# Scaling and adding rows on VectorE, in place of ScalarE and GpSimd, in one of two halves of a batch

**Profile.** The page is one execution under the profiler, slowest core; times in us unless marked ns, Lnnn a source line. Parts: engine busy times, 40 slices in busy tenths (PEclk is TensorE's granted clock), DMA queues, the critical chain, the costliest instruction groups (busy, mean ns, idle before and its releaser), DMA issues.

```text
span 797.1 us, 13227 instructions
## 1 busy us (share of the span) xinstructions
PE 755.3 (95%) x3654; PEld 562.5 (71%) x3654; DVE 611.4 (77%) x1587; ACT 571.0 (72%) x1245; POOL 241.7 (30%) x295
## 2 busy tenths in 40 slices
PE   7899999999999999999997889999799999999986
PEld 4666666767666657888545567667688888888875
DVE  2767777778787866777787978653898998999995
ACT  5968786877778684665863953561699998989884
POOL 0100000000000010000202652292448686878661
PEclk9999999999999999999998999999999999999998
DMA  8530110101000000000000000010000110110001
GB/s 300 212 106 1 54 54 0 53 0 53 0 26 26 1 0 1 0 0 1 0 1 0 0 2 1 1 53 28 28 1 13 51 45 14 53 39 27 14 28 39
DMA packets 22990, 26.44 MB, mean 33 GB/s; under 512 B 1184, under 2 KB 18848, under 8 KB 22944
## 3 DMA queue, kind: packets, MB, share of 16 engines
q1 hardware_dynamic: 22944, 25.90, 9.6%
HBM read 17.50 MB, written 4.19 MB: 27 GB/s over the span
## 4 chain that ended last, share of the span: by engine, by line
PE 35%; DVE 10%; ACT 8%; issue 7%; POOL 2%; DVEq 0%; ACTq 0%; POOLq 0%
PE psO L700 7%; PE psS L1135 7%; PE psS L1220 5%; PE psT L633 4%; PE psS L1166 3%; ACT H L1337 2%; ACT arena L1339 1%; DVE arena L822 1%; ACT arena L723 1%; PE psS L659 1%; PE psB L617 1%; PE psT L1145 1%; PE psS L700 1%; DVE arena L815 1%; ACT arena L781 1%
## 5 line engine op out<-in xcount | busy, mean ns | idle before, releaser
L700 PE MATMUL psO<-arena 128*128 128x256 f32 x480 | 115.2, 383 | 6.0 <-ACT arena L749 4.2
L351 PE MATMUL psO<-arena 128*128 128x512 f32 x256 | 120.2, 593 | 0.0
L464 ACT COPY arena<-psT 128x512 f32<-128x512 f32 x128 | 68.8, 590 | 54.8 <-PE psT L335 54.6
L700 PEld LDWEIGHTS psO<-arena 128*128 128x128 f32 x480 | 87.0, 190 | 21.9 <-issue 7.9
L996 POOL TENSOR_SCALAR negmax<-rowmax 128x1 f32<-128x1 f32 x64 | 12.8, 201 | 271.9 <-DVE rowmax L544 271.9
L723 ACT ACTIVATE arena<-arena,negmax 128x1024 f32<-128x1024 f32 x64 | 74.8, 1169 | 25.7 <-DVE negmax L822 25.5
L538 DVE SCALAR_TENSOR_TENSOR arena<-psS,G 128x1024 f32<-128x1024 f32 x64 | 77.8, 1216 | 18.8 <-PE psS L302 14.9
L822 DVE CUSTOM_DVE_ANT_0 arena<-arena,G 128x1024 f32<-128x1024 f32 x64 | 88.8, 1388 | 0.0
L544 DVE CUSTOM_DVE_ANT_0 arena<-psS,arena 128x1024 f32<-128x1024 f32 x64 | 78.4, 1225 | 11.2 <-DVE arena L538 8.6
L469 ACT ACTIVATE arena<-arena,negmax 128x1024 f32<-128x1024 f32 x64 | 74.5, 1164 | 1.7 <-POOL negmax L996 1.7
L633 PE MATMUL psT<-ident,arena 128*128 128x128 f32 x512 | 66.5, 273 | 4.6 <-ACT arena L781 3.0
(11 more groups left out here) (197 smaller groups left out, 1516.1 us busy)
## 6 DMA issues: line engine op xcount, KB each, us to landing
arena<-xt_dram SPq DMA_DIRECT2D x8, 512.0 KB, 4.5
X<-adj_dram SPq DMA_DIRECT2D x4, 1024.0 KB, 10.5
X<-adjt_dram SPq DMA_DIRECT2D x4, 1024.0 KB, 8.1
X<-x_dram SPq DMA_DIRECT2D x8, 512.0 KB, 3.7
arena<-X SPq DMA_DIRECT2D x8, 512.0 KB, 2.9
out_dram<-arena SPq DMA_DIRECT2D x15, 256.0 KB, 2.3
out_dram<-arena SPq DMA_DIRECT2D x2, 128.0 KB, 1.8
wl2S<-wl_dram SPq DMA_DIRECT2D x1, 192.0 KB, 9.2
```

Source lines behind the costliest of these rows:

```text
L351: mm = nc.tensor.matmul(psO[:], hN[:, q, m, 0:C], PT[:, hq, m, :], start=(m == 0), stop=(m == NT - 1))
L700: mm = nc.tensor.matmul(o, hN[:, q, m, 0:C], PT[:, pair // 2, m, pair % 2 * 2 * P:(pair % 2 + 1) * 2 * P], start=(m == 0), stop=(m == NT - 1))
```

**Timings so far.**

| kernel before | value |
|---|---|
| median of 3 runs | 797.74 us |
| the profiled execution, its own time | 798.84 us |
| its span in the profile | 797.1 us |
| mean granted TensorE clock | 0.993 |
| TensorE (matmul) busy, whole span | 755.3 us (95%) |
| VectorE busy | 611.4 us (77%) |
| ScalarE busy | 571.0 us (72%) |
| GpSimd busy | 241.7 us (30%) |
| window 682.2 to 709.7 (27.50 us, about one batch of the last layer): TensorE, VectorE, ScalarE, GpSimd busy | 27.06, 25.27, 24.58, 21.00 us |

**Computes.**

```python
Wh = jnp.einsum('bnf,fo->bno', h, W)
a1, a2 = (a[:Fout, 0], a[Fout:, 0])
s1 = Wh @ a1
s2 = Wh @ a2
e = s1[:, :, None] + s2[:, None, :]
e = jnp.where(e >= 0, e, ALPHA * e)
e = jnp.where(adj_matrix[None] == 0, -jnp.inf, e)
attention = jax.nn.softmax(e, axis=-1)
h_prime = jnp.einsum('bij,bjo->bio', attention, Wh)
...
x = _layernorm(x + _L3_gnn_ref(x, adj, L3_gnn_W, L3_gnn_a), axis=-1)
```

**Patch.** In the last layer, for the first half of each batch that is finished in the loop, VectorE runs `half_rows` (the helper that the first layer uses: one fused operation per tile, psB times 1/sum plus X, into Y) at its step 3, just ahead of the statistics. ScalarE's scaling at r = 0 and GpSimd's addition at r = 3 go. The second half stays as it was. y0_ok for the first half is now signalled by VectorE, and res_ok counts the second half alone.

```diff
-                    if k.prev and r in (0, 4) and k.index != B:
-                        rows(b - 1, r // 4)
+                    if k.prev and r == 4 and k.index != B:
+                        rows(b - 1, 1)
...
                     if k.prev and r in (3, 7):
                         h = r // 7
-                        dve.wait_ge(A["res_ok"], b * 2 - 1 + h)
+                        if h:
+                            dve.wait_ge(A["res_ok"], b)
+                        else:
+                            dve.wait_ge(A["back_done"], b * 2 - 1)
+                            dve.wait_ge(A["rs_ok"], b * 2 - 1)
+                            dve.wait_ge(A["out_ok"][0], b * 16)
+                            half_rows(dve, A, Y, b - 1, 0)
                         half_stats(dve, A, Y, b * 2 - 2 + h, h)
...
-                    if k.prev and r in (3, 7):
-                        h = r // 7
-                        pool.wait_ge(A3["y0_ok"], k.b * 2 - 1 + h)
+                    if k.prev and r == 7:
+                        pool.wait_ge(A3["y0_ok"], k.b * 2)
                         alone(pool)
-                        y = Y[:, h].rearrange("p t c -> p (t c)")
-                        nc.gpsimd.tensor_tensor(y, y, X2[:, bass.ds((k.b - 1) * N + h * HN, HN)],
+                        y = Y[:, 1].rearrange("p t c -> p (t c)")
+                        nc.gpsimd.tensor_tensor(y, y, X2[:, bass.ds((k.b - 1) * N + HN, HN)],
                                                 ALU.add).then_inc(A3["res_ok"], 1)
```

**Forecast.** TensorE was taken to bound the last layer's attention stage. A delay of 1.6 us staying in each of six batches, 9.6 us, and nothing elsewhere gave 807.4 us, between 802 and 812.5; slower 86%.

**Effect.** New time over old: 1.0215, so slower.

| | before | after |
|---|---|---|
| time, median | 797.89 us (4 runs, 796.74 to 798.89) | 815.21 us (4 runs, 813.75 to 817.2) |
| ratio to before | | 1.0215, 95% interval 1.0202 to 1.0227 |
| span of the profiled execution | 797.1 us | 812.5 us |
| mean granted TensorE clock | 0.993 | 0.982 |
| TensorE busy | 755.3 us (95%) | 757.8 us (93%) |

The last line is worked out from the starts of L709 (TensorE's transposes of the next input into psB) in batches 2 and 6: 625.84 and 735.31 us before, 628.20 and 748.91 after. The kernel is slower by 17.3 us, and the profiles differ by 15.4 us: 11.2 us in these four periods, 2.4 us ahead of them and 1.8 us behind them.

A forecast was written before the change was run, and what follows sets the result against it.

The forecast's parts named there:

- TensorE bounds this stage, and what matters is whether transfers arrive in time, not the load: Last layer's attention, window around one batch: TensorE busy 27.06 of 27.50 us, VectorE 25.27; timely transfers to TensorE matter.
- The rows come behind two passes, so TensorE's transposes wait for them: At VectorE's step 3: rows end at about 683.05, so TensorE's transposes into psB (L709) start 2.15 us later.
- Without GpSimd's addition beside it the masking pass loses 1.05 us: VectorE's masking pass, 2.29 us beside GpSimd's addition, would take about 1.2, giving VectorE back about 1.05 us.
- Of the delay 1.6 us stay in each batch, 6 x 1.6 = 9.6 us: Statistics-to-statistics loop: 1.9 us delay per batch, 1.6 expected to stay, in six batches with L709 behind changed rows: 9.6 us.
- 1.6 us stay because VectorE waits less for TensorE elsewhere: In each batch's loop: of 1.9 us delay 1.6 stay, as VectorE waits less for TensorE elsewhere.
- Outside those batches nothing: Outside the six batches where L709 stands behind the changed rows, no change in time was expected.

**Why the prediction was right about the direction and wrong about the size.**

The main cause of the outcome: TensorE may refill the bank psB only when the rows have been read out of it, and the change puts that reading behind two long passes of VectorE. TensorE stands idle for about 2.6 us in each of five batches, and in four of them its clock then falls to half. With such a wait alone added to the kernel before, and no work moved, the kernel took 816.63 us, against 815.21 us with the change. With the changed kernel's same four operations one step earlier on VectorE it took 801.00 us.

Point by point:

- "TensorE bounds this stage, and what matters is whether transfers arrive in time, not the load": held. VectorE has the same operations in the changed kernel and in the one with the rows a step earlier, and 1.77% of the time before lie between them (2.15% against 0.38%).
- "The rows come behind two passes, so TensorE's transposes wait for them": held. They waited 14.0 us in six batches, 2.55 to 2.95 us in five of them and 0.66 us in the first. The four operations took 1.12 us, 1.2 us was estimated.
- "Without GpSimd's addition beside it the masking pass loses 1.05 us": failed in four of the five batches with a long wait. The pass took 1.97 or 1.98 us there, against 2.21 to 2.29 us before, because GpSimd's next operation, a bound over 1,024 columns, moved up into the gap and met the same pass. In batch 2 it started behind the pass, which took 1.21 us.
- "Of the delay 1.6 us stay in each batch, 6 x 1.6 = 9.6 us": this sum, the whole forecast slowdown, was too small. The step that failed is that idleness of TensorE was priced by its length alone. A second price, the half clock behind the wait, was left out: about 1.6 us in each of four batches, 6.5 us on the whole kernel. With the wait filled by unused matmuls, so that the delay stayed and the clock held, the kernel took 808.34 us, and the period of a batch was 28.95 us, 1.58 us above the 27.37 us of before. So 1.6 us was right for the delay of one batch, and the delay came five times and not six: 5 x 1.58 = 7.9 us.
- "1.6 us stay because VectorE waits less for TensorE elsewhere": failed, so the agreement of 1.6 with 1.58 us is partly luck. In the four periods from batch 2 to batch 6, VectorE's wait for TensorE ahead of its score passes grew, from 0.6 us before to 4.5 us with the filled wait. What went are TensorE's own waits for ScalarE's copies out of psO, 2.1 us in these periods before and none with the filled wait. The rest of what was absorbed is not traced. The gain on the masking pass that went into the delay also came to 0.3 us in most batches, and not to 1.05 us.
- "Outside those batches nothing": 801.00 us with the rows a step earlier leaves 0.38% (0.23% to 0.52%), about 3 us. With them there a batch takes 27.79 us, 0.42 us more than before. In the same four periods TensorE waits 4.2 us for ScalarE's copies out of psO, against 2.1 us before. The masking pass of the third tile stands behind the rows there, which may be why those copies come later; that is read from one profile and was not tested by itself.

The sum by measured ratios, on 798 us: 0.81%, 6.5 us, is the half clock; 0.96%, 7.7 us, is the delay of TensorE (1.34% - 0.38%, a difference of two kernels and not measured by itself); 0.38%, 3 us, is left with the rows a step earlier.

On the clock, the Trainium skill (page "TensorE: Matmul & The Clock Gate", section "HAM oscillation — how this bites in real kernels") describes a loop in which TensorE waits for a DMA in every round and so begins every round at 1.2 GHz. The trace agrees for batches 3 to 6, where the wait is for VectorE: the granted clock was 0.50 in the 2.42 us behind the wait of batch 3. In batch 2 the clock held.

**What to carry to other kernels.**

A semaphore is worth what its place in the sender's program order is worth: before moving work to another engine, read off when that engine reaches the place and compare it with when the receiver wants the signal; 1.12 us of work per batch cost 17 us in all here, and 3 us one step earlier. A wait that is put into a matrix engine that hardly waited can have two prices, its length and a half clock behind it (here behind four of five long waits), and the second shows as slower operations and a lower granted clock, not as idle time. Work removed from beside a contended operation gives little back if the neighbour's next operation moves into its place: here 0.3 us of 1.05.

**What the runs showed of the hardware that was not expected.**

Idleness of similar length did not always bring the clock down. In the kernel after, TensorE waited 2.95 us in batch 2 and the transposes behind took 0.66 us, at full clock; it waited 2.58 us in batch 3 and they took 1.11 us. And near 575 us, ahead of all changed work, TensorE is idle for 2.87 us in the kernel before and in the one with the rows a step earlier. Before, the four matmuls of L659 then take 1.95 us; in the other kernel they take 3.63 us (timeline, TensorE):

```profile
574.88 1.06 PE L633 MATMUL psT<-ident,arena 128*128 128x128 f32 x8 [2.87 <-ACT arena L781]
575.78 3.63 PE L659 MATMUL psS<-arena,w1tS 128*128 128x512 f32 x4
```

The clock of the window 563 to 592 us was 1.00 in the profile of before and 0.94 in all four others. With one profile of each it stays open whether that is chance or has to do with how the programs differ. The 1.7 us between these two groups is not shown to be a part of the 3 us that remain with the rows a step earlier, and the clocks of all runs speak against it: the mean granted clock is 0.987 to 0.992 in the eight runs of the kernel before beside it (0.990 on average), and 0.990 to 0.993 in its own five (0.991 on average).

VectorE's masking pass and GpSimd's operations took turns here, they did not slow each other evenly. Before, GpSimd's addition ran from 680.61 to 681.89 and the pass, begun 0.07 us after it, ended 1.08 us after that end. After, GpSimd's bound began at 653.79, and the pass begun at 654.01 took 1.97 us. With the rows a step earlier the pass was first, at 654.79, and took its normal 1.21 us, while GpSimd's operation, begun at 655.08, took 1.91 us against 1.11 us for the same kind undisturbed at 653.11. The Trainium skill (page "SBUF — State Buffer", sections "Who interferes with whom" and "Summary: rules for kernel authors") says that the port pair these two engines share is an exclusive lock, which the operation that starts first keeps to its end, for a VectorE operation with two inputs in SBUF against one of GpSimd that reads SBUF; the masking pass reads its tile and G there, and the three cases agree.
